# Experts of the first layer store and add into four zeroed regions instead of adding into the residual

**Trace summary.** One profiled execution on the slowest core, in us unless ns is written; L12 is line 12 of the kernel. 1 busy time (PEld: TensorE's weight loads), 2 busy tenths in 40 slices (PEclk: granted clock), 3 DMA queues, 4 the chain that ended last, 5 costly groups with the idle time before them and its releaser, 6 DMA issues. The chain is left out here.

```text
span 1049.2 us, 29074 instructions
## 1 busy us (share of the span) xinstructions
PE 807.4 (77%) x10491; PEld 609.3 (58%) x10492; DVE 551.3 (53%) x2145; ACT 534.5 (51%) x1002; POOL 452.9 (43%) x450
## 2 busy tenths in 40 slices
PE   3989888887210689777752599999999999489996
PEld 3777666665100266554441266776777765278995
DVE  1477666676378644433112345666566553545554
ACT  1444445553000123222211499999999999256663
POOL 2121122221200478888873221844854736424443
PEclk9999999998655599989885699999999999789999
DMA  2281111101220334444332653634544452123331
GB/s 55 58 215 46 46 30 45 40 15 32 58 7 0 77 62 65 66 71 69 58 35 42 155 157 69 143 107 103 125 116 115 103 128 58 43 85 89 93 90 35
DMA packets 73164, 78.79 MB, mean 75 GB/s; under 512 B 19611, under 2 KB 61467, under 8 KB 73059
## 3 DMA queue, kind: packets, MB, share of 16 engines
q1 hardware_dynamic: 53251, 58.03, 22.2%
q0 software_dynamic: 19136, 17.96, 9.5%
q10 hardware_dynamic: 672, 1.34, 0.5%
HBM read 46.89 MB, written 30.83 MB: 74 GB/s over the span
## 5 line engine op out<-in xcount | busy, mean ns | idle before, releaser
L1438 ACT ACTIVATE d_weights<-d_ps 125x750 f32<-125x750 f32 x384 | 284.5, 794 | 33.2 <-PE d_ps L1273 23.1
L1273 PE MATMUL d_ps<-d_qs,d_ks 96*32 96x375 bf16 (+1 forms) x3072 | 196.5, 328 | 13.2 <-DMA d_qs<-split_q 12.4
L1365 PE MATMUL d_ps<-d_weights,d_v_wide 125*32 125x188 f32 (+2 forms) x2944 | 190.7, 330 | 0.0
L537 POOL TENSOR_TENSOR rs<-ve,minus_half 125x6 f32<-125x6 f32 x24 | 32.5, 1354 | 199.7 <-DVE ve L587 199.7
L1365 PEld LDWEIGHTS d_ps<-d_weights,d_v_wide 125*32 125x32 f32 x2944 | 94.5, 111 | 30.7 <-ACT d_weights L1438 0.5
L981 POOL DMA_INDIRECT residual_rows<-c_ys,c_ids_out x64 | 101.5, 1586 | 24.0 <-issue 20.7
L1273 PEld LDWEIGHTS d_ps<-d_qs,d_ks 96*32 96x32 bf16 (+1 forms) x3072 | 76.4, 96 | 58.6 <-issue 20.0
L1507 POOL DMA_INDIRECT moe_rows<-d_rows,d_place x48 | 59.0, 1229 | 115.2 <-DVE d_place L1672 78.5
L970 POOL DMA_INDIRECT c_xs<-x_rows,c_ids x64 | 63.6, 994 | 80.9 <-DVE c_ids L1078 65.9
L1056 ACT ACTIVATE c_hT<-c_ps,c_b 128x512 f32<-128x512 f32 x64 | 44.0, 687 | 96.0 <-PE c_ps L1019 95.7
L1920 POOL DMA_INDIRECT out<-e_out,e_token x54 | 52.4, 971 | 74.5 <-DVE e_out L2023 74.2
(11 more groups left out here) (277 smaller groups left out, 1589.5 us busy)
## 6 DMA issues: line engine op xcount, KB each, us to landing
e_rows<-moe_rows SPq DMA_DIRECT2D x54, 128.5 KB, 2.1
split_k<-d_parts SPq DMA_DIRECT2D x8, 562.5 KB
d_ks<-split_k SPq DMA_DIRECT2D x16, 281.2 KB
d_qs<-split_q SPq DMA_DIRECT2D x15, 281.2 KB
c_w<-L_ffn_W SPq DMA_DIRECT2D x16, 256.0 KB, 3.1
split_q<-d_parts SPq DMA_DIRECT2D x7, 562.5 KB, 3.9
xpad<-x SPq DMA_DIRECT2D x16, 187.5 KB, 3.2
x_rows<-x SPq DMA_DIRECT2D x8, 375.0 KB
```

The costliest lines, as they stand in the source:

```text
L1273: mm = pe.matmul(out[c:end], lhsT[:, c:end], rhs, tile_position=(0, c), **flags)
L1365: mm = pe.matmul(ps_ao[half][32 * j:32 * j + 32, columns], v_wide[:, i, GROUP_HEADS * g + j, :], weights[:, s % WEIGHT_RING, j, columns], ...
L1438: act.activation(weights[:, s % WEIGHT_RING, 2 * u:2 * u + 2, :], ps_scores[u], ACT.Sigmoid, scale=HEAD_D ** -0.5)\
```

**Starting point.**

- median of 3 runs: 1052.92 us (1052.36 to 1054.49)
- the profiled execution's own time: 1050.92 us
- its span: 1049.2 us
- busy: PE, DVE, ACT, POOL: 807.4, 551.3, 534.5, 452.9 us
- DMA: 78.79 MB in 73164 packets

**Task.**

```python
h = conv(x)                                             # 8 x 750 tokens of 128
h = h + causal_attention(layernorm(h))
# first ffn: each of 8 experts takes its 1024 best tokens (a token can be taken by several experts, or by none)
vals, idx = top_k(softmax(x_flat @ Wr, axis=0).T, 1024)
h_e = gelu(x_flat[idx] @ W1 + b1)
weighted = vals[..., None] * (h_e @ W2 + b2)
h = h + zeros.at[idx.reshape(-1)].add(weighted.reshape(-1, 128))
h = h + sigmoid_attention(layernorm(h))
h = h + top1_ffn(layernorm(h))
```

**Modification.** Four regions of DRAM, each as large as the residual, are filled with zeros during the convolution stage (32 stores of 384 KB). Experts 0 and 1 store into regions 0 and 1, experts 2 and 3 add to them; experts 4 and 5 store into regions 2 and 3, experts 6 and 7 add. An expert that adds waits for the landing of the expert that stored to its region, two experts before. The residual is loaded back during the experts' stage. Regions 0 and 1, and batches 0 to 3 of region 2, are loaded and added to it by VectorE there (20 pieces of 125 x 768); the other 12 pieces in the attention's stage, just ahead of a batch's statistics. The weights of experts 2 to 7 are loaded from ScalarE's queue, those of 0 and 1 from SP's as before.

```diff
+REGION_OF = (0, 1, 0, 1, 2, 3, 2, 3)
+REGIONS = max(REGION_OF) + 1
+LATE_RING = 4
...
+def early_pieces():
+    return [(r, n) for r in range(REGIONS - 2) for n in range(BATCH)] + [(REGIONS - 2, n) for n in range(BATCH // 2)]
+def late_pieces():
+    return [(r, n) for n in range(BATCH) for r in range(REGIONS - 2, REGIONS) if (r, n) not in early_pieces()]
+def load_late_piece(sp, T, regions, piece):
+    r, n = late_pieces()[piece]
+    if piece >= LATE_RING:
+        sp.wait_ge(T.late_added, piece - LATE_RING + 1)
+    sp.dma_start(T.addend[piece % LATE_RING][:], in_batch(regions[r], n)).then_inc(T.addend_loaded[piece % LATE_RING], 16)
...
 # convolution and causal attention, SP
+            def fill_regions(b):
+                row = sp.snap(SEQ * b)
+                for region in regions:
+                    sp.dma_start(region[bass.ds(row, SEQ), :].rearrange("(p i) d -> p (i d)", i=TILES), nothing[:])\
+                        .then_inc(regions_filled, 16)
...
                         load_x(sp, src)
+                    fill_regions(b + 1)
...
+            sp.wait_ge(nothing_made, 1)
             step(-1, True, False, False)
...
 # the same stage, GpSimd
+            pool.memset(nothing[:], 0.0).then_inc(nothing_made, 1)
...
 # experts, SP
-            for e in range(EXPERTS):
...
-            for r in range(RING):
-                sp.wait_ge(scattered[r], 64 * (GROUPS // RING))
-            load_residual(sp, T, h2_rows, 0, T.h3_loaded[0])
+            load_weights(sp, 0)
+            load_weights(sp, 1)
+            sp.wait_ge(y_read, 1)
+            for n in range(BATCH):
+                sp.dma_start(T.resid[:, n * TILES:(n + 1) * TILES, :], in_batch(h2_rows, n)).then_inc(resid_loaded, 16)
+            for piece, (r, n) in enumerate(PIECES):
+                if n == 0:
+                    wait_landed(completed(r))
+                wait(sp, added, piece - ADDENDS + 1)
+                sp.dma_start(addend[piece % ADDENDS][:], in_batch(regions[r], n)).then_inc(addend_loaded[piece % ADDENDS], 16)
+            wait_landed(EXPERTS - 1)
+            load_late_piece(sp, T, regions, 0)
...
 # experts, GpSimd
             def scatter(G):
-                if G and G % PER_EXPERT == 0:
-                    for last in range(G - PER_EXPERT, G):
-                        pool.wait_ge(scattered[last % RING], 64 * (last // RING + 1))
+                e = G // PER_EXPERT
+                adds = REGION_OF[e] in REGION_OF[:e]
+                if adds and G % PER_EXPERT == 0:
+                    before = max(n for n in range(e) if REGION_OF[n] == REGION_OF[e])
+                    for first in range(PER_EXPERT * before, PER_EXPERT * (before + 1)):
+                        pool.wait_ge(scattered[first % RING], 64 * (first // RING + 1))
                 pool.wait_ge(y_scaled, G + 1)
                 for i in range(GROUP):
                     pool.indirect_dma_start(
-                        out=h2_rows[:, :], out_offset=bass.IndirectOffsetOnAxis(ap=ids_out[:, G % RING, i:i + 1], axis=0),
-                        in_=ys[:, G % RING, i, :], in_offset=None, compute_op=ALU.add).then_inc(scattered[G % RING], 16)
+                        out=regions[REGION_OF[e]][:, :],
+                        out_offset=bass.IndirectOffsetOnAxis(ap=ids_out[:, G % RING, i:i + 1], axis=0),
+                        in_=ys[:, G % RING, i, :], in_offset=None,
+                        compute_op=ALU.add if adds else ALU.bypass).then_inc(scattered[G % RING], 16)
...
 # experts, ScalarE
+                if G % PER_EXPERT == 1 and 2 <= G // PER_EXPERT + 1 < EXPERTS:
+                    load_weights(act, G // PER_EXPERT + 1)
...
 # experts, VectorE
+            def add(piece):
+                r, n = PIECES[piece]
+                batch = T.resid[:, n * TILES:(n + 1) * TILES, :]
+                if piece == 0:
+                    dve.wait_ge(resid_loaded, 16 * BATCH)
+                wait(dve, added, piece - BATCH + 1)
+                dve.wait_ge(addend_loaded[piece % ADDENDS], 16 * (piece // ADDENDS + 1))
+                dve.tensor_tensor(batch, batch, addend[piece % ADDENDS][:], ALU.add).then_inc(added, 1)
...
+                for _ in range(ADDS_PER_GROUP):
+                    if piece < len(PIECES) and G >= PER_EXPERT * (completed(PIECES[piece][0]) + 1) + LOOK_AHEAD + 2:
+                        add(piece)
+                        piece += 1
...
 # second attention, SP
-        load_residual(sp, T, h3_rows, 1, h3_loaded[1])
+        load_late_piece(sp, T, regions, 1)
...
-        for n in range(2, BATCH):
-            load_residual(sp, T, h3_rows, n, h3_loaded[2])
+        load_late(3)
         for b in range(1, BATCH):
...
+            load_late(b + 3)
...
 # second attention, VectorE
         def prepare_stats(b):
+            batch = T.resid[:, TILES * b:TILES * (b + 1), :]
+            for piece, (_, n) in enumerate(LATE):
+                if n == b:
+                    dve.wait_ge(T.addend_loaded[piece % LATE_RING], 16 * (piece // LATE_RING + 1))
+                    dve.tensor_tensor(batch, batch, T.addend[piece % LATE_RING][:], ALU.add).then_inc(T.late_added, 1)
+                    dve.drain()
```

More of the change, by code:

```diff
@@ L74, in constants, with in_batch, completed @@
     T.blanks_stored = ctx.enter_context(nc.semaphore("blanks_stored"))
-    T.h3_loaded = [ctx.enter_context(nc.semaphore(f"h3_loaded_{n}")) for n in range(3)]
-    return T
-def load_residual(sp, T, rows, n, semaphore):
-    sp.dma_start(T.resid[:, n * TILES:(n + 1) * TILES, :],
-                 rows[n * SEQ:(n + 1) * SEQ, :].rearrange("(p i) d -> p i d", i=TILES)).then_inc(semaphore, 16)
+    T.addend = [ctx.enter_context(nc.sbuf_tensor(f"addend_{n}", [TILE, TILES, D], F32)) for n in range(LATE_RING)]
+    T.addend_loaded = [ctx.enter_context(nc.semaphore(f"addend_loaded_{n}")) for n in range(LATE_RING)]
+    T.late_added = ctx.enter_context(nc.semaphore("late_added"))
+    return T
+def in_batch(rows, n):
+    return rows[n * SEQ:(n + 1) * SEQ, :].rearrange("(p i) d -> p i d", i=TILES)
+def completed(region):
+    return max(e for e in range(EXPERTS) if REGION_OF[e] == region)
+def early_pieces():
[7 more added lines that the diff above has]
+    sp.dma_start(T.addend[piece % LATE_RING][:], in_batch(regions[r], n)).then_inc(T.addend_loaded[piece % LATE_RING], 16)
 def late_weights(nc, ctx, T):
@@ L153, in conv_and_causal_attention @@
 def conv_and_causal_attention(nc, T, x, conv_w, conv_b, wq, bq, wk, bk, wv, bv, gamma, beta, wr,
-                              h2_rows, x2_rows, logits_rows, a1, f1, moe_rows):
+                              h2_rows, x2_rows, logits_rows, regions, a1, f1, moe_rows):
     with ExitStack() as ctx:
@@ L212, in conv_and_causal_attention @@
         rs3 = sb("rs3", [TILE, TILES])
+        nothing = sb("nothing", [TILE, TILES * D])
         ps = ctx.enter_context(nc.psum_tensor("ps", [128, 8, 512], F32))
@@ L246, in conv_and_causal_attention @@
         x2_ready = sem("x2_ready")
+        nothing_made, regions_filled = sem("nothing_made"), sem("regions_filled")
         h2_stored, x2_stored, logits_stored = sem("h2_stored"), sem("x2_stored"), sem("logits_stored")
@@ L312, in _ @@
             sp.wait_ge(logits_stored, 16 * BATCH)
+            sp.wait_ge(regions_filled, 16 * REGIONS * BATCH)
         @block.tensor
@@ L894, in _, with experts_by_token_choice @@
             dve.drain()
-def experts_by_token_choice(nc, T, x2_rows, h2_rows, w1, b1, w2, b2):
+def experts_by_token_choice(nc, T, x2_rows, h2_rows, regions, w1, b1, w2, b2):
     GROUP = 4
@@ L907, in experts_by_token_choice @@
     PER_EXPERT = GROUPS // EXPERTS
+    ADDENDS = 8
+    ADDS_PER_GROUP = 3
+    PIECES = early_pieces()
     with ExitStack() as ctx:
@@ L928, in experts_by_token_choice @@
         ys = sb("c_ys", [128, RING, GROUP, D])
+        addend = [sb(f"c_addend_{n}", [TILE, TILES, D]) for n in range(ADDENDS)]
         ps = ctx.enter_context(nc.psum_tensor("c_ps", [128, 8, 512], F32))
@@ L943, in experts_by_token_choice @@
         y_done, y_read, y_scaled = sem("c_y_done"), sem("c_y_read"), sem("c_y_scaled")
+        resid_loaded = sem("c_resid_loaded")
+        addend_loaded = [sem(f"c_addend_loaded_{n}") for n in range(ADDENDS)]
+        added = sem("c_added")
         block = ctx.enter_context(nc.Block())
@@ L948, in wait, with load_weights, wait_landed @@
                 eng.wait_ge(semaphore, value)
+        def load_weights(eng, e):
+            parity = e % 2
+            wait(eng, y_read, PER_EXPERT * (e - 1))
+            eng.dma_start(b1_sb[parity][:], b1[e]).then_inc(w_loaded[parity], 16)
+            eng.dma_start(w1_sb[parity][:], w1[e]).then_inc(w_loaded[parity], 16)
+            eng.dma_start(w2_sb[parity][:], w2[e].rearrange("(f p) d -> p f d", p=128)).then_inc(w_loaded[parity], 16)
+            eng.dma_start(b2_sb[parity][:], b2[e].partition_broadcast(128)).then_inc(w_loaded[parity], 16)
         @block.sync
         def _(sp):
-            for e in range(EXPERTS):
```

(50 more changed lines are left out.)

**Effect.** Faster: a run takes 1.5% less time than it did.

The changed kernel takes 1036.81 us (median of 4 runs, 1036.62 to 1037.62) against 1052.64 us before (now a median of 4 runs, 1051.05 to 1054.49), a ratio of 0.9848, 95% interval 0.9835 to 0.9861: 15.8 us less. Its profiled span is 1034.9 us against 1049.2.

A forecast was written before the change was run, and what follows sets the result against it. GpSimd, issuing back to back from first scatter to last, was taken as the bound; -19.5 - 2.1 + 1.2 + 1.0 - 1.0 = -20.4 us from 1052.9 gave about 1032.5 us, 1026 to 1041 in 8 of 10 cases.

The forecast's parts named there:

- Stores, -19.5 us forecast: Experts' stage: 32 of 64 scatters become plain stores at 0.97 us, 0.61 us less each, 19.5 us in all.
- dearer price: Milder case for the experts' stage: stores at 1.229 us give only 11.4 us, hence 1041 us; no separate chance given.
- A storing group stays bound by GpSimd, at 10.3 us: Experts' stage: a store group takes about 10.3 us, above TensorE's 9.8 us, so nearly all the saving shows.
- The wait at the last expert's boundary, -2.1 us: GpSimd's gap at the last expert, 2.43 us instead of 0.30 us, goes with the removed wait: 2.1 us saved.
- The other 31 adds lie on VectorE, which has room: All adds but batch 0's last-region add were put on VectorE, with no time added to the sum.
- +1.2 us there: Between last landing and attention's statistics: batch 0's add of 768 elements with its drain costs about 1.2 us.
- The fills, +1 us: Convolution stage: 32 fills (12.3 MB) on DMA engines busy 0.23; 1 us allowed.
- fewer loads at the attention's start, -1 us: Attention's start: fewer loads there may give back 1 us.
- the way to the slower side: Fills queued ahead of x loads and x2 stores: 7 us for each of eight batches, 1088 us; slower overall given 0.05.

**Why the prediction was right in its main term and missed two costs.**

**Main cause.** The time fell from 1052.64 to 1036.81 us because half of the experts' scatters are plain stores, and a store holds GpSimd for about 0.97 us where a scatter-add takes about 1.57 us. GpSimd issues without a break through that stage, so each saved 0.6 us shows. Making all scatters adds again, with everything else of the change kept, gave 1058.49 us; putting only the stores into the kernel before (which leaves out of the sum whatever stood in the stored rows) gave 1032.08 us, and shortened the stretch from first to last scatter from 185.45 to 165.78 us, by 19.7 us.

**Stores, -19.5 us forecast.** Right: 19.7 us with the stores alone. The price of 0.97 us was taken from a plain scatter elsewhere in the kernel before (0.971 us). The prediction kept a dearer price open, 1.229 us from another plain scatter, which would have given 11.4 us; that case did not come. It put that price down to a bounds check, and this reading was wrong: in the kernel both scatters have one, also that of 0.971 us. They differ in the row, 257 numbers at 1.229 us and 128 at 0.971 us, and the new stores have rows of 128 and no bounds check. So a bounds check is not what costs; that the row's length does was not tested.

**A storing group stays bound by GpSimd, at 10.3 us.** Right: three of them took 30.87 us, 10.3 each, with TensorE busy 26.45 us of it.

**The wait at the last expert's boundary, -2.1 us.** Right: the idle time before that scatter went from 2.43 to 0.30 us, with stores alone in the kernel before it stayed, at 2.55 us, and with every scatter an add but the waits as changed it was gone too.

**"The other 31 adds lie on VectorE, which has room", priced at nothing.** This step failed for the 20 adds in the experts' stage. VectorE had room, but its adds hold up GpSimd, which had none. Under three adds in a row (2.69 us from 495.52 us) two gathers took 1.63 and 1.41 us, and 0.96 and 0.94 us with the adds cut; the mean of all gathers rose from 0.994 to 1.030 us. With the adds cut from 768 to 6 elements (the loads kept, nearly all of the regions left out of the sum) the stretch of scatters fell from 167.80 to 163.75 us, by 4.05 us, and the time to 1032.07 us. The Trainium skill, Advanced Engine Details and Errata, Miscellaneous Facts, says that the Pool engine shares a read and a write interface with VectorE and conflicts with VectorE instructions that run in a two-port mode or have two SBUF inputs. By that rule these adds, with both inputs in SBUF, collide; this trace agrees, with up to 0.7 us on a gather. The ten adds that come after the attention's first score product cost nothing that shows: from there to the end it took 456.67 us against 457.34.

**The path from the last landing to the attention.** The forecast had +1.2 us there, for one add and its drain. The add took 0.94 us and the statistics began 1.04 us after its start, but by then only 0.4 us was left of it: the attention's stage itself began sooner after the load's issue, GpSimd's first instruction 4.42 us behind it instead of 5.06. That is luck, as with every scatter an add it was 5.07 us in the same code. Up to the first score product 0.7 us more was lost; batch 1's add lies there too, and no run separates it. The 1.1 us together agree with the forecast in size, not in the working. Missed was that the last scatters themselves land later. Four loads of the third region, which VectorE could use about 3.9 us apart, run beside them, and the load that the attention needs was issued 3.81 us after GpSimd's last scatter instead of 1.81. Without these four loads and their adds it was 1.81 us again, and with the loads kept and the adds cut short it was 4.40 us: the loads cost a term of 2.0 us. The Trainium skill, DMA: Bandwidth & Descriptors, Issuing engines are not separate DMA queues, says that DMAs of all issuing engines run on the same 16 DMA engines and interleave. The trace agrees: loads from SP's queue delayed the landing of GpSimd's scatters by 2.0 us.

**The fills, +1 us, and fewer loads at the attention's start, -1 us.** No run isolates either, and sizes of this kind are within what the runs scatter. The first scatter started 0.9 us later; across kernels the first gather moved by 4 us in its start without a pattern that follows the fills. The DMA engines' share in the first 300 us rose from 0.23 to 0.33 and TensorE's busy time there hardly moved (217.66 to 219.00 us), so the way to the slower side, every batch held up 7 us by its fills, did not happen. From its first score product on the attention took 0.7 us less, which may be the fewer loads or scatter.

**The sum.** -19.7 for the stores, +4.05 for the stretched issue and -2.1 for the boundary give -17.75; the traces show -17.65. With +0.9 ahead, +2.0 for the landing, +1.1 to the first score product and -0.7 after it, the span moves by -14.3 us, as measured (1049.2 to 1034.9). The forecast's sum was -20.4 us, so it missed 6.1 us, and these are the two costs that it did not see: 4.05 us of held-up issue and 2.0 us of landing. That 1032.5 us is only 4.3 us from the measured 1036.81 is in part luck: it was counted from 1052.92 us, and the profiled execution of the kernel before took 1050.92 us.

**What to carry to other kernels.**

Where GpSimd's issue bounds a stage, count its indirect DMAs by kind: one that accumulates costs more issue than one that stores, and trading half of the accumulates for stores can pay for extra traffic, here from 78.79 to 103.37 MB. Before moving the rest of the sum to an engine "with room", ask whether that engine shares something with the one that has none; here VectorE's adds of SBUF with SBUF showed no cost in the attention, which TensorE bounds (busy 99.42 of the 100 us from 600 us on, GpSimd 49.33). That moving the other 20 adds there, or spacing them out, would win back the 4 us was not tried. And keep bulk loads that nothing waits for yet away from the transfers whose landing ends the stage.

**What was not expected of the hardware.**

- A VectorE instruction of 0.75 us with float32 input and float16 output, both in SBUF (the mask of an expert's slots), holds up GpSimd's issue as the adds do. In the kernel before, at 433.54 us, no add of the change is there, and the gather under it takes 1.49 us instead of 0.94:

```profile
433.54 0.75 DVE L1065 TENSOR_SCALAR reached<-slot_row,start_of 128x1024 f16<-128x1024 f32 x1
```

```profile
433.64 1.49 POOL L970 DMA_INDIRECT c_xs<-x_rows,c_ids  x1 [0.30 <-issue]
```

- In the changed kernel the hold on one GpSimd instruction stayed below 0.7 us however much of it lay under adds: 2.69 us of adds in a row lengthened what ran beside them by 0.6 to 1.1 us in all, not by 2.69.
- Four reads of 375 KB became usable only 3.9 us apart while the last scatter-adds were in flight and the last of them 3.9 us later too, after GpSimd's last issue (adds at 533.66, 537.59, 541.61 and 545.48 us; last scatter's end 541.83 us). Why they take so long is not shown.
